# Three small attentions: products and signals in another order, and constant products on TensorE in the first periods

### What does this kernel compute?

```python
logits = jnp.einsum('bqhd,bkhd->bhqk', q, k) * scale          # layer 0, after apply_axial_rope
attn = jnp.einsum('bhqk,bkhd->bqhd', jax.nn.softmax(logits, axis=-1), v)
...
scores = jnp.where(causal, scores, jnp.finfo(scores.dtype).min)   # layer 1
mod = MOD_SCALE * jnp.tanh(attn @ A)
...
q = (_ln((x @ Wq + bq).reshape(b, s1, H, HD), qn_w, qn_b))        # layer 3
ctx = _attn(qT, k_main, v_main) + DCA_WEIGHT * _attn(qT, k_dca, v_dca)
```

### What does the change do?

The stages get a new order within a slot, one for each kind, and some new slots. In dca the squares become a stage of their own, apart from the copy of q and k to fresh. qk_pad is counted twice an item, once after q and once after k, so that the transposes of q wait for q alone. Some waits of value and mod move by an item. In the periods up to 0 PE also does 3 (rope) or 6 (causal, dca) bf16 products of constants in every slot, into a PSUM bank that nobody reads before it is written anew.

```diff
             if seg:
-                OFF.update(copy_x=-12, project=-9, heads=-8, rstd=-8, pads=-6, turn_av=3 * NS + 1, attended=3 * NS + 1,
+                OFF.update(copy_x=-11, project=-9, squares=-9, heads=-8, rstd=-8, pads=-6, turn_av=3 * NS + 1, attended=3 * NS + 1,
                            turn_out=4 * NS, out=4 * NS + 1, add=4 * NS + 2)
             elif causal:
-                OFF.update(copy_x=-12, project=-10, heads=-9, pads=-7, turn_av=3 * NS + 1, attended=3 * NS + 1,
+                OFF.update(copy_x=-12, project=-9, heads=-8, pads=-6, turn_av=3 * NS + 1, attended=3 * NS + 1,
                            turn_out=4 * NS, out=4 * NS + 1, add=4 * NS + 2, mod=4 * NS + 3)
             else:
                 OFF.update(copy_x=-16, project=-13, heads=-12, pads=-7, turn_av=2 * NS + 2, attended=2 * NS + 2,
-                           turn_out=2 * NS + 5, out=2 * NS + 6, add=2 * NS + 7, stats=2 * NS + 7)
+                           turn_out=2 * NS + 5, out=2 * NS + 6, add=2 * NS + 6, stats=2 * NS + 6)
...
-                STAGES = [("attended", NG), ("add", 1), ("turn_max", 2), ("score", NS), ("turn_av", NG), ("rstd", 2 * seg),
-                          ("copy_x", 1), ("score_t", NS), ("av", NS), ("pad_max", 1), ("turn", 4), ("turn_out", 1), ("out", 1), ("mod", int(causal)),
-                          ("project", 1), ("value", 1), ("heads", 2), ("pads", 1 + seg), ("stats", int(kind == "rope"))]
+                TIMES = dict(score=NS, score_t=NS, av=NS, turn=4, turn_max=2, turn_av=NG, attended=NG, rstd=2, pads=1 + seg)
+                if seg:
+                    ORDER = ("score_t", "turn_max", "score", "turn_av", "attended", "rstd", "copy_x", "av", "add", "pad_max", "turn", "heads",
+                             "turn_out", "out", "project", "pads", "squares", "value")
+                elif causal:
+                    ORDER = ("score_t", "turn_max", "score", "turn_av", "attended", "copy_x", "av", "add", "pad_max", "turn", "heads",
+                             "turn_out", "out", "value", "project", "mod", "pads")
+                else:
+                    TIMES["heads"] = 2
+                    ORDER = ("turn_max", "score", "score_t", "av", "turn_av", "attended", "copy_x", "add", "pad_max", "turn", "heads",
+                             "turn_out", "out", "project", "value", "pads", "stats")
+                STAGES = [(name, TIMES.get(name, 1)) for name in ORDER]
...
                         for u in range(NS):
+                            if filler and isinstance(beta, int) and beta <= 0:
+                                filler()
                             for stage, back, n in slot_ops(beta, u):
...
                     def value(b, n, r):
...
-                            if causal:
-                                pe.wait_ge(qT_sb.sem, qT_sb.at(b - before, 1))
+                        if causal and not (isinstance(b, int) and b <= before):
+                            pe.wait_ge(qT_sb.sem, qT_sb.at(b - before - 1, 1))
...
                     def turn(b, n, r):
-                        if n == 0:
-                            pe.wait_ge(qk_pad.sem, qk_pad.at(b, 1))
+                        if n % 2 == 0:
+                            pe.wait_ge(qk_pad.sem, qk_pad.at(b, n // 2 + 1))
...
                     def mod(b, n, r):
                         pe.wait_ge(x_done.sem, x_done.at(b, 1))
+                        later = (OFF["mod"] - OFF["value"]) // NS
+                        if not isinstance(b, int) or b + later < BATCH:
+                            pe.wait_ge(v_sb.sem, v_sb.at(b + later, 1))
...
+                    def filler():
+
+                        for _ in range(24 // NS):
+                            pe.matmul(PS[3][:, 0:2 * P], IDENTB[:, :], CAUSAL[:, :, :].rearrange("p a t -> p (a t)"), start=True, stop=True,
+                                      skip_group_check=True)
...
# DVE: causal copies q and k to fresh at once; the sums of squares of dca become a stage
+                            ch.link(dve.tensor_copy(fresh[:, :, :].rearrange("p a n -> p (a n)"), PS[6][:, :]))
+                            dve.sem_inc(qk_read.sem, 1)
+
+                    def squares(b, n, r):
...
-                        split_slots(ch, 0, r)
-                        split_slots(ch, 1, r)
-                        ch.settle()
-                        dve.sem_inc(qk_pad.sem, 1)
+                        for part in range(2):
+                            split_slots(ch, part, r)
+                            ch.settle()
+                            dve.sem_inc(qk_pad.sem, 1)
...
# ACT, dca
-                    def heads(b, n, r):
-                        if n:
-                            return
+                    def squares(b, n, r):
                         act.wait_ge(qk_ps.sem, qk_ps.at(b, 1))
                         if not (isinstance(b, int) and b == 0):
                             act.wait_ge(rstd_in.sem, rstd_in.at(b - 1, 1))
                         act.activation(prod[:, :, :].rearrange("p a n -> p (a n)"), PS[6][:, :], ACT.Square).then_inc(sq_done.sem, 1)
+
+                    def heads(b, n, r):
                         if not (isinstance(b, int) and b == 0):
-                            act.wait_ge(qk_pad.sem, qk_pad.at(b - 1, 1))
+                            act.wait_ge(qk_pad.sem, qk_pad.at(b - 1, 2))
                         act.copy(fresh[:, :, :].rearrange("p a n -> p (a n)"), PS[6][:, :]).then_inc(qk_read.sem, 1)
```

More of the change, by code:

```diff
@@ L470, in small_attention @@
             AVT = PS[5] if NS == 8 else PS[6]
-            begin(BATCH, copied=1, ctx_loaded=0 if causal else 16 * len(segs), qk_ps=1, qk_read=1, v_ps=1, qk_pad=1, qkT_ps=4,
+            begin(BATCH, copied=1, ctx_loaded=0 if causal else 16 * len(segs), qk_ps=1, qk_read=1, v_ps=1, qk_pad=2, qkT_ps=4,
                   qkT_sb=4, v_sb=1, s_ps=NS, s_max=NS, m_pad=1, mT_ps=2, mT_sb=2, st_ps=NS, p_exp=NS, av_ps=NS,
@@ L527, in values_in_psum, with run @@
                     return PS[7][:, 0:DIM].rearrange("p (h e) -> p h e", h=NH)
-                def run(eng, stages, start_of_period=None, end_of_period=None):
+                def run(eng, stages, start_of_period=None, end_of_period=None, filler=None):
                     def period(beta, phase):
@@ L608, in stats @@
                         ln_rstd(pool, ln_var.at(b, 1), b, 1)
-                    stages = dict(copy_x=copy_x, stats=stats)
+                    stages = dict(copy_x=copy_x)
                     if seg:
                         stages["rstd"] = head_rstd
+                    if kind == "rope":
+                        stages["stats"] = stats
                     run(pool, stages)
@@ L842, in mod @@
                         ins.then_inc(q_ps.sem, 1)
+                    def filler():
+                        for _ in range(24 // NS):
+                            pe.matmul(PS[3][:, 0:2 * P], IDENTB[:, :], CAUSAL[:, :, :].rearrange("p a t -> p (a t)"), start=True, stop=True,
+                                      skip_group_check=True)
                     run(pe, dict(score=score, score_t=score_t, av=av, turn_av=turn_av, turn=turn, turn_max=turn_max, turn_out=turn_out,
-                                 out=out_, mod=mod, value=value, project=project))
+                                 out=out_, mod=mod, value=value, project=project), filler=filler)
                 @block.vector
@@ L939, in heads @@
                         elif causal:
[L940 to L952, removed]
+                            ch.link(dve.tensor_copy(fresh[:, :, :].rearrange("p a n -> p (a n)"), PS[6][:, :]))
+                            dve.sem_inc(qk_read.sem, 1)
+                    def squares(b, n, r):
+                        dve.wait_ge(sq_done.sem, sq_done.at(b, 1))
+                        sums = hsum[:, :, :].rearrange("p a h -> p (a h)")
+                        chain[0].link(dve.tensor_reduce(sums, prod[:, :, :].rearrange("p a (h e) -> p (a h) e", e=HD), AX, ALU.add))
+                        dve.tensor_scalar(hvar[:, :, :].rearrange("p a h -> p (a h)"), sums, 1.0 / HD, 1e-6,
+                                          ALU.mult, ALU.add).then_inc(rstd_in.sem, 1)
                     def pads(b, n, r):
@@ L1062, in end_of_period @@
                         chain[0].close()
-                    run(dve, dict(score=score, pad_max=pad_max, heads=heads, pads=pads, attended=attended, add=add, stats=stats), start_of_period, end_of_period)
+                    stages = dict(score=score, pad_max=pad_max, pads=pads, attended=attended, add=add)
+                    if seg:
+                        stages["squares"] = squares
+                    else:
+                        stages["heads"] = heads
+                    if kind == "rope":
+                        stages["stats"] = stats
+                    run(dve, stages, start_of_period, end_of_period)
                 @block.scalar
@@ L1125, in _ @@
                     if seg:
-                        stages["heads"] = heads
```

(1 more changed line is left out.)

### Where does the old version spend its time?

One profiled execution on the slowest core, in us unless ns is written; L12 is line 12 of the kernel. 1 busy time (PEld: TensorE's weight loads), 2 busy tenths in 40 slices (PEclk: granted clock), 3 DMA queues, 4 the chain that ended last, 5 costly groups with the idle time before them and its releaser, 6 DMA issues. The chain is left out here.

```text
span 2735.2 us, 46638 instructions
## 1 busy us (share of the span) xinstructions
PE 2365.9 (86%) x16022; PEld 1890.3 (69%) x16031; DVE 1648.4 (60%) x3862; ACT 1111.5 (41%) x2327; POOL 690.7 (25%) x622
## 2 busy tenths in 40 slices
PE   5999935699999499989799999969778897989998
PEld 3666623499999366668679889858656666856667
DVE  5677467666667644456678888846745654522227
ACT  2455412344444154522367777732134443112211
POOL 2001000132322100022355555422244422510014
PEclk7899656799999799999999999989968887899999
DMA  2000030110000100000200000000000004121112
GB/s 81 5 6 4 1 121 0 62 45 9 4 8 1 62 1 1 1 6 1 89 5 9 6 4 1 1 33 1 4 3 5 5 3 163 52 109 45 45 41 83
DMA packets 36585, 77.11 MB, mean 28 GB/s; under 512 B 8801, under 2 KB 29921, under 8 KB 33330
## 3 DMA queue, kind: packets, MB, share of 16 engines
q1 hardware_dynamic: 33330, 66.36, 6.8%
q0 software_dynamic: 3072, 8.39, 0.9%
HBM read 58.22 MB, written 16.52 MB: 27 GB/s over the span
## 5 line engine op out<-in xcount | busy, mean ns | idle before, releaser
L987 DVE TENSOR_REDUCE nmax<-PS 128x4 f32<-128x512 f32 (+1 forms) x320 | 168.9, 578 | 171.7 <-PE PS L735 165.7
L1102 ACT ACTIVATE pT<-PS 128x512 f32<-128x512 f32 x256 | 149.7, 600 | 109.2 <-PE PS L758 108.5
L233 POOL TENSOR_TENSOR LNR<-LNV,MHALF 128x4 f32<-128x4 f32 (+4 forms) x48 | 41.4, 862 | 488.9 <-DVE LNV L227 487.9
L2627 PE MATMUL PS<-EXP_routed,XT_routed 128*128 x312 | 143.4, 603 | 2.3 <-DVE XT_routed L2704 2.3
L779 PE MATMUL PS<-pT,vs 128*32 128x128 f32 (+1 forms) x2048 | 135.6, 308 | 0.4 <-ACT avT L1112 0.4
L2015 ACT ACTIVATE H<-PS 128x512 f32<-128x512 f32 x64 | 38.2, 597 | 231.4 <-PE PS L1946 231.4
L605 POOL TENSOR_TENSOR hrstd<-hvar,MHALF 128x16 f32<-128x16 f32 x32 | 93.0, 2907 | 153.0 <-DVE hvar L951 153.0
L416 PE MATMUL PS<-IDENT,xn 128*128 128x128 f32 x224 | 42.6, 374 | 93.2 <-DVE xn L358 49.6
L1234 POOL TENSOR_TENSOR WREG<-WREG,STAT 128x512 f32<-128x512 f32 x64 | 66.5, 1040 | 217.5 <-DVE STAT L1354 217.5
L1084 ACT CAST qT<-PS 128x512 fp32r<-128x512 f32 x96 | 56.2, 585 | 149.4 <-PE PS L694 149.4
L1946 PE MATMUL PS<-XHI,WHI 128*128 128x512 f32 x256 | 102.5, 400 | 12.1 <-POOL WLO L2024 11.7
(11 more groups left out here) (400 smaller groups left out, 7606.8 us busy)
## 6 DMA issues: line engine op xcount, KB each, us to landing
EXP_routed<-experts SPq DMA_DIRECT2D x8, 1536.0 KB, 11.1
WREG<-weights SPq DMA_DIRECT2D x4, 1536.0 KB, 8.2
rows_in<-ZERO SPq DMA_DIRECT2D x1, 4992.0 KB, 16.2
XG_routed<-rows_in SPq DMA_DIRECT2D x39, 128.0 KB, 2.0
rows_out<-Y_routed SPq DMA_DIRECT2D x39, 128.0 KB, 1.7
WREG<-weights SPq DMA_DIRECT2D x2, 2129.0 KB, 11.7
WREG<-weights SPq DMA_DIRECT2D x2, 2048.5 KB, 9.5
WREG<-wo SPq DMA_DIRECT2D x2, 2048.0 KB, 7.9
```

The lines of the kernel that those rows point to most:

```text
L987: ins = dve.tensor_reduce(dst, S[:, :, lo:hi], AX, ALU.max, negate=True)
L1102: act.activation(pT[:, u % PB, :], PS[2 + u % 2][:, :], ACT.Exp, scale=float(HD) ** -0.5).then_inc(p_exp.sem, 1)
L2627: ins = pe.matmul(bank[:, :], XT[:, c % 3, k, :], EXP[:, bass.ds(off + (which * GU + k * UH), UH)], start=(k == 0), stop=(k == KD - 1))
```

### How long did it take before?

| | before |
|---|---|
| time, median of 3 runs | 2731.23 us (2725.31 to 2733.55) |
| profiled execution | 2737.03 us, span 2735.2 us, granted clock 0.902 |
| PE busy | 2365.9 us (86%) |
| DVE, ACT, POOL busy | 60%, 41%, 25% |
| rope, 34 to 374 us of the span | PE busy 295.5 of 340 us, clock 0.80 |
| causal, 918 to 1172 us | PE busy 227.9 of 254 us, clock 0.97 |
| dca, 2006 to 2312 us | PE busy 261.3 of 306 us, clock 0.82 |

### What was predicted before the run?

The prediction had PE leading in all three small attentions. Its terms, -13 - 8 - 6 - 4 + 14 - 6, summed to -23 us, giving 2708 us with a range of 2672 to 2745 us.

### What happened to the run time?

New time over old: 0.9757, so faster.

The kernel after takes 2661.78 us (median of 4, 2655.93 to 2664.14), against 2728.27 us (median of 4): a ratio of 0.9757, 95% interval 0.9724 to 0.9789. The two profiled executions differ by more than the medians, by 81 us (spans of 2735.2 and 2654.2 us).

The account below looks back on a forecast made before the run.

Parts of the forecast that it names:

- Waits of the last attention: Last attention: signalling q apart, moving copies and squares, and reordering remove 0.9 of PE's 1.5 us wait per item; 14 items, -13 us.
- Clock of the last attention: Last attention: fewer gaps, fewer clock drops; 1.2 of the 3.0 us a slow item costs returns over 7 items, -8 us.
- First attention: First attention: the earlier add removes about half of PE's wait for DVE's X (6.4 us in 8 items); 16 items, -6 us.
- Causal attention: Second attention: runs near full clock and nearly full; a guessed gain of 4 us.
- Filler and fills: Three fills: filler costs at most 68 us, mostly fits PE's 56 us idle; delays +14 us, higher clock gives back 6 us.
- bound of 0.26 us for a product: Fills: one filler product costs at most 0.26 us, since four passes of 256 fp32 columns take 1.03 us.
- The way to the other side: Fillers hold up fills by 40 us while moved stages shift waits to the next product: about 2755 us; slower given 0.23.

### Why the direction was right and the size too small

The main cause is the new order of the stages in the last attention. With the moves of that attention alone, without the filler and with the other two attentions in their old order, the kernel took 2664.2 us (ratio 0.9783, 0.9708 to 0.9859); with the whole change but that order put back it took 2721.9 us (ratio 0.9978). The moves remove PE's three waits in each item, and the clock, which had fallen in seven of the ten full items, stays whole: an item went from 17.1 us on average to 13.5 us, the body of the attention from 202.6 to 163.6 us. That the order is needed is shown; whether it would do without the new slots, the split squares and the split signal of q and k was not tried.

What failed in the forecast of -23 us is the size of its terms, above all the two of the last attention (-13 and -8 us where the body lost 39 us) and the clock of the first, which it put at nothing.

- *Waits of the last attention, forecast -13 us.* The forecast took 0.9 of 1.5 us per item away, over 14 items, and left out a third wait, 0.46 us for ACT's copy of qT. All three went: 15.4 to 13.5 us at full clock, 1.9 us an item. Only about ten items have the full length, the others drain the pipeline, so by items this is about 19 us; the traces of the bodies give 23 us (next point). The size per item was half of what came.
- *Clock of the last attention, forecast -8 us.* The forecast gave back 1.2 of the 3.0 us that a slow item costs, over seven slow items. An item averaged 17.1 us where it would have taken 15.4 us at full clock, so the clock cost 1.7 us an item, 17 us over the ten full ones, and the change gave all of it back. That it hangs on PE's idle time here is shown: in the old order, with 12 constant products in the wait for q, the full items took 15.5 us instead of 15.6 and 18.2 us in turn, and the kernel 2690.1 instead of 2721.9 us. The body then took 186.9 us, between 202.7 us without the products and 163.6 us with the new order: 16 us of the 39 are the clock's and 23 the waits'.
- *First attention, forecast -6 us for half of PE's wait for X, which DVE's add writes.* At full clock its item went from 17.0 to 16.5 us, about 5 us over ten full items. The number came out near, but partly by luck: the wait for X went whole (6.4 us in 136 us), and one of 8.9 us for otok, DVE's normalised output, came in its place; all of PE's waits there went from 12.5 to 11.0 us. The clock was not in the forecast: 0.84 before, 0.98 after, and the body 33 us shorter in the trace. With its old order put back the kernel took 2687.6 us, 25.8 us more than the whole change. Why the clock stays up here is open: PE's waits hardly shrank. It also varies: with the same new order of this attention the body took 230.6, 233.9 and 253.3 us in three traces with the filler and 253.3 us in one without; in the old order it took 256.9 to 265.5 us in three.
- *Causal attention, forecast -4 us, a guess.* Its items went from 14.7 to 13.5 us, 13 us in the body, at clock 1.0 both times; PE was busy 124.8 of 133 us and then 121.9 of 122 us, so here only waits went. Its fill got 2.5 us longer by the moves without the filler. It was not tried alone.
- *Filler and fills, forecast +14 and -6 us.* The filler shows no net effect: without it the kernel took 2660.4 us, with it 2661.8 us, and alone on the kernel before it gave 0.997 (0.9942 to 0.9999). By the traces with and without it, it costs 4.5 and 3.3 us in the fills of the second and third attention. It did raise the clock of the first fill from 0.59 to 0.84, but the first item ended only 2.1 us earlier, less than the 4.7 us by which two traces of the same code differ there (86.9 and 91.6 us). The forecast's bound of 0.26 us for a product was high: the 12 constant products in the wait for q took 1.48 us, 0.12 us each.
- *The way to the other side*, that fillers hold the fills up by 40 us and the waits only shift, did not come in the last attention, where the waits are gone, nor in the fills. In the first attention the waits did mostly shift, from X to otok.

The parts measured by medians do not add up: 64 us for the last attention alone and 25.8 us for the first are more than the 66.5 us of the whole. Without the filler, the moves of the first and the causal attention together show only 4 us (2664.2 us without them, 2660.4 us with them, on two chips). The interval of the former run is wide (38 to 80 us), and the first attention's clock differs from execution to execution; the traces, 46 to 49 us for the last attention with its fill, 13 us for causal's body and up to 33 us for the first, are the better split. Which engine's new order in the last attention matters most was not tried.

The Trainium skill, "TensorE: Matmul & The Clock Gate", section "What's actually happening", says that the engine is throttled by default and that activity releases it. The trace agrees where constant products in a wait took the clock of the last attention's full items from 0.88 to 1.00; it does not in the first attention of the kernel before, where the clock stood at 0.50 from 102 to 119 us with PE busy all the time.

### What carries over to other kernels?

Where PE is busy for nine tenths of a pipeline's item and its clock still falls now and then, price a short wait twice: its own length, and the stretches at half clock that may come of it; here 23 and 16 us, and both went when the stages were reordered. List every wait of an item first, since the one that was left out, 0.46 us, was a quarter of the sum. To find out which share is the clock's, put constant products that fit into the wait and keep the wait itself: what that gives back is the clock's. Look also at what waits in the place of a wait that is gone. Products that filled only the first periods did not protect the items behind them.

### What did the runs show of the hardware?

In the last attention of the kernel before, with waits of 0.46 to 0.78 us, 1.9 us in an item of 15.4 us, the granted clock fell to its lower level (half, 1.2 of 2.4 GHz) in seven of ten full items, and with these waits gone it stood at 1.00. The causal attention with PE at 124.8 of 133 us kept it at 1.00. So did the first attention of the kernel before from 136 to 272 us, with 11.7 us of 136 idle, so waits of this kind do not bring the clock down everywhere:

```profile
136.00:272.00 136.00, 124.29 (x1395) 88.95 (x1396) 99.03 (x318) 76.10 (x144) 12.68 (x24) 1.00 0.02 5
```

Nor did a busy PE alone bring it back: earlier in the same attention, from 102 to 119 us, the clock stood at 0.50 while PE was busy for all of the 17 us with fp32 transposes, products of 24 and 26 rows and others of 128 rows:

```profile
102.00:119.00 17.00, 17.00 (x103) 11.51 (x98) 7.13 (x24) 5.90 (x11) 1.59 (x3) 0.50 0.01 4
```

What kept it down there was not tried.
